# Where each tile's expert block is loaded from: a DRAM copy in place of the resident SBUF copy

## The chip, the cores and the metric

The kernel runs on one NeuronCore of a Trainium2 chip. The metric is the device time of one execution, in microseconds (us). Beside the times there is one profiled execution of the kernel before, with a trace of all engines: PE (matrix products), PEld (its weight loads), DVE (VectorE), ACT (ScalarE), POOL (GpSimd), SP (the queue that issues most transfers), and 16 DMA engines.

## What is computed

One transformer layer on 16 batches of 512 tokens with 128 features: a layer norm, a linear attention with rotary embedding, a 5-tap convolution on v and a gate, a residual; then a second layer norm and a mixture of 8 experts with the two best experts for each token.

```python
x = x + attn(layernorm(x), Wq, Wk, Wv, Wg, Wo, lepe_w, lepe_b)
n = layernorm(x)
top_v, top_i = top_k(softmax(n @ gate_w.T), 2)
for e in range(8):                          # h is 512 wide
    h = silu(n @ w1[e] + b1[e])
    out = out + (h @ w2[e] + b2[e]) * comb_w[..., e:e + 1]
x = x + out
```

## The kernel before

**Attention stage.** A loop over steps of one batch each (lines 1136 to 1216 for DVE, with like loops on PE, ACT and POOL) computes attention, routing and the slot of each token in a list kept for its expert. POOL scatters each token's normalised row twice into `rows_in` in DRAM (line 878). In steps 0 to 3, two experts a step, the raw weights `wraw` are split into a high and a low part so that three single-precision passes give a product of full precision: ACT writes the high part (line 739), DVE the low part (line 1114, semaphore `w_low`). Both parts, the biases and a one-hot code of the expert lie in `wres`, 8 blocks of 128 partitions by 2061 floats (`WBLOCK`, line 42), that is 8244 bytes a partition and 1030.5 KB a block. SP meanwhile loads `x` and the raw weights, and then clears `rows_out` in DRAM in 28 pieces of 1280 KB, three or so a step (line 403, paced by `x2_ready`, line 407).

**Tile stage.** The lists are cut into tiles of 512 rows, 39 at most, each of one expert. For tile t, SP loads 512 rows `xg` from `rows_in` (line 422) and the expert's block into one of three buffers `wst` (line 428). Which expert it is SP reads from a table that was computed on the chip (line 426, `value_load`), since routing decides it. PE computes `up` (four chunks) and `down` (four chunks, two chunks behind), each as three products (lines 489 to 491); ACT applies the silu (844), DVE splits the result again into `hh` and `hl` (1417, 1419). In the middle of tile t-1 (c == 1, line 1423) DVE reads the code in tile t's block (`weights`, lines 1380 to 1389), and so waits for that block's arrival; the split of the next chunk is queued behind this wait. ACT scales the result into `yo` (830) and SP stores it to `rows_out` (435).

**The order on SP** in turn t of its loop (line 452) is: `load_rows(t+1)`, `load_weights(t)`, `store_rows(t-3)`; in turns 5 to 7 also the ends of the lists are filled with zeros (412). In turn 8 (`TABLE_AT`, line 453) it waits for the whole table, for these fills and for all scatters before it goes on.

**Gathers.** POOL gathers the two result rows of each token from `rows_out`, batch by batch (lines 926, 931 and 935, eight of 128 rows for each batch). Before each batch it waits until the tiles that hold its rows are stored (lines 919 to 921). DVE adds them and SP writes the batch out (450).

**A short tail of DVE code in the attention stage.** The table for the first nine tiles is worked out in small pieces (`early_piece`, line 1256), called between links of the routing chain. In steps 11 to 15 each of its five calls begins with a wait for DVE's own counter `tb` (line 1262), whether the call has a piece to do or not.

Of the kernel before, what the change touches and what calls it, by code (L numbers as in the profile page):

```python
# [8 lines left out]
F32 = mybir.dt.float32  # L9
# [5 lines left out]
P = 128  # L15
# [9 lines left out]
E = 8  # L25
# [16 lines left out]
WBLOCK = 2 * WPACK + BPACK  # L42
# [47 lines left out]
def build(nc, x, first, w_proj, second, late, tables_k, table, w_experts, b_experts, out):  # L90


    rows_in = nc.dram_tensor("rows_in", (DUMP * TS + TS, ROW), F32, kind="Internal").ap()
    rows_out = nc.dram_tensor("rows_out", (OUT_ROWS, D), F32, kind="Internal").ap()

    with ExitStack() as ctx:
        def sb(name, shape, dt=F32):
            return ctx.enter_context(nc.sbuf_tensor(name, shape, dt))
# [4 lines left out]
        def sem(name):  # L103
            return ctx.enter_context(nc.semaphore(name))
# [9 lines left out]
        wres = sb("wres", [P, E, WBLOCK], F32R)  # L114
# [143 lines left out]
        def b_part(block, at, n):  # L258
# [15 lines left out]
            tail_set early_read touch_e pos_e key_psum_e cum_psum_e pick_e table_psum_e table_e cum_psum fill_ready tails_in dummy_in tb diag_ready touch_psum pick_ready table_psum table_ready need_ready  # L274
            xg_in0 xg_in1 xg_in2 wst_in0 wst_in1 wst_in2 x_tr xTh_ready xTl_ready wsel_ready wv_ready
            h_psum h_silu h_high h_cast h_low y_psum yT_saved yo_tr yo_ready stored0 stored1 stored2
            clear_in got0_0 got0_1 got0_2 got0_3 got0_4 got0_5 got0_6 got0_7 got0_8
            got1_0 got1_1 got1_2 got1_3 got1_4 got1_5 got1_6 got1_7 got1_8 first_added combined out_in""".split()
        s = {n: sem(n) for n in names}

        def after(eng, name, n, alone=False):


            if n <= 0:
                return
            eng.wait_ge(s[name], n)
            if alone:
                eng.nop(nofuse=True)
# [81 lines left out]
        def _(sp):  # L370
# [31 lines left out]
            def clear(n):  # L402
                sp.dma_start(pieces[:, n * CLEAR:(n + 1) * CLEAR].rearrange("p (n w) -> p n w", w=TSUB * D),
                             zeros.unsqueeze(1).to_broadcast([P, CLEAR // (TSUB * D), TSUB * D])).then_inc(s["clear_in"], 16)

            for n in range(N_CLEAR):
                after(sp, "x2_ready", n * 10 // N_CLEAR + 2)
                clear(n)
# [16 lines left out]
            def load_weights(t):  # L425
                e = sp.value_load((texp_e if t < N_EARLY else texp)[0:1, t:t + 1], min_val=0, max_val=E - 1)
                after(sp, "yT_saved", t - NBUF + 1)
                sp.dma_start(wst[t % NBUF][:].bitcast(F32),
                             wres[:, bass.ds(e, 1), :].rearrange("p a w -> p (a w)").bitcast(F32)
                             ).then_inc(s[f"wst_in{t % NBUF}"], 16)  # L430

            def store_rows(t):
# [2 lines left out]
                sp.dma_start(rows_out[bass.ds(r, TS), :].rearrange("(p j) w -> p j w", p=P), yo[t % NBUF][:]  # L435
                             ).then_inc(s[f"stored{t % NBUF}"], 16)

            sp.wait_ge(s["w_low"], E)
            sp.wait_ge(s["bres_in"], 16)
            sp.wait_ge(s["clear_in"], N_CLEAR * 16)  # L440
            sp.wait_ge(s["table_e"], 2)
            scattered(EARLY_FROM)
            for name in ("conv_psum", "k_sin", "vtok_ready", "ks_masked", "q_rot"):
                sp.wait_ge(s[name], NB)
            load_weights(0)
            load_rows(0)

# [4 lines left out]
            for t in range(LAST_STEP + 1):  # L452
                if t == TABLE_AT:
                    load_weights(t)
                    store_rows(t - NBUF)
                    sp.wait_ge(s["table_ready"], 3)
                    sp.wait_ge(s["tails_in"], E * 16)
                    sp.wait_ge(s["dummy_in"], 16)
                    scattered(NB)
                    load_rows(t + 1)  # L460
                else:
                    if real(t + 1):
                        load_rows(t + 1)
                    if real(t) and t > 0:
                        load_weights(t)
                    if real(t - NBUF):
                        store_rows(t - NBUF)
                if t == TAILS_AT:
                    sp.wait_ge(s["fill_ready"], 1)
                if TAILS_AT <= t < TAILS_AT + TAILS_IN:  # L470
                    for e in range((t - TAILS_AT) * E // TAILS_IN, (t - TAILS_AT + 1) * E // TAILS_IN):
                        fill_end(e)
                if added(t - 2) is not None:
                    leave(added(t - 2))
# [471 lines left out]
        def _(dve):  # L946
# [61 lines left out]
            def chain(n, i=NB, par=0):  # L1008

                done = [n]  # L1010

                def link(ins, between=None):

                    done[0] = done[0] + 1
                    ins.then_inc(s["rt"], 1)
                    if between is not None and i < NB:
                        if between < 4 * SUB:
                            statistic(i, par, between)
                        else:
                            early_piece(i, between - 4 * SUB)  # L1020
                    after(dve, "rt", done[0])
                return link
# [195 lines left out]
            tb = [0]  # L1218
# [37 lines left out]
            def early_piece(i, k):  # L1256

                def piece(ins):
                    tb[0] += 1
                    ins.then_inc(s["tb"], 1)  # L1260

                after(dve, "tb", tb[0])
                at, n = (i - EARLY_AT, k), EARLY_FROM
                if at == (-1, 0):
                    dve.wait_ge(s["table_in"], 16)
                    nc.vector.tensor_copy(val16[:], entry_val)
                if at == (0, 0):
                    dve.wait_ge(s["early_read"], 1)
                    piece(nc.vector.tensor_reduce(cum[:, 0:n], cum_sel[:, 0:n, :], AX_X, ALU.add))
                if at == (0, 1):  # L1270
                    piece(nc.vector.tensor_scalar(touched16[:, 0:n], cum[:, 0:n], entry_from, None, ALU.is_gt))
                if at == (0, 2):
                    piece(nc.vector.tensor_scalar(valid[:], cum[:, n - 1:n], entry_from, float(TS), ALU.subtract, ALU.is_ge))
                if at == (0, 3):
                    piece(nc.vector.tensor_reduce(n_touched[:], touched16[:, 0:n], AX_X, ALU.add))
                if at == (0, 4):
                    piece(nc.vector.tensor_tensor(n_touched[:], n_touched[:], valid[:], ALU.mult))
                if at == (1, 0):
                    piece(nc.vector.scalar_tensor_tensor(key[:], n_touched[:], float(RE), entry_no, ALU.mult, ALU.subtract))
                if at == (1, 1):  # L1280
                    nc.vector.tensor_scalar(diag16[:], idn, n_touched[:], None, ALU.mult).then_inc(s["touch_e"], 1)
                if at == (2, 0):
                    dve.wait_ge(s["early_read"], 2)
                    piece(nc.vector.tensor_scalar(ahead[:], key_row[:], key[:], None, ALU.is_gt))
                if at == (2, 1):
                    piece(nc.vector.tensor_reduce(pos[:], ahead[:], AX_X, ALU.add))
                if at == (2, 2):
                    nc.vector.tensor_scalar(pick16[:, 0:N_EARLY], tile_no[:, 0:N_EARLY], pos[:], valid[:], ALU.is_equal, ALU.mult
                                            ).then_inc(s["pick_e"], 1)
                if at == (2, 3):  # L1290
                    piece(nc.vector.tensor_scalar(rest[:], pos[:], float(N_EARLY), None, ALU.is_lt))
                if at == (2, 4):
                    piece(nc.vector.tensor_tensor(sel[:], rest[:], valid[:], ALU.mult))
                if at == (3, 0):
                    piece(nc.vector.tensor_scalar(rest[:], sel[:], -1.0, 1.0, ALU.mult, ALU.add))
# [217 lines left out]
```

## Time and profile before

| what | us |
|---|---|
| median of 3 runs | 562.88 (561.9 to 564.76) |
| the profiled execution | 565.81 |
| its span in the trace | 564.0 |
| attention stage, up to the first block load | 0 to about 257 |
| first tile's first product to the last gather's issue | 274.6 to 556.8 |

The span is what the trace covers; 1.8 us of the profiled execution lie around it. Busy times are sums over the span, and stages have different limits, so the rows below are taken stage by stage.

### The profile page before, as it was taken

The page shows a single profiled execution, that of the slowest core. Times are in us where ns is not written, and L with a number is a line of the kernel's source. Part 1 is how long each engine was busy: PE and PEld are TensorE (multiplying, and loading weights), DVE is VectorE, ACT ScalarE, POOL GpSimd, SP SyncE. Part 2 cuts the span into 40 slices and gives each one's busy share as a digit, 9 for nine tenths or more (in the row PEclk, how much of TensorE's full clock was granted, in tenths as well). Part 3 has the DMA queues.
Part 4 walks back from the last instruction along what each step waited for, and adds up shares of the span by engine and source line. Part 5 has one row for each costly group of instructions (what it writes and reads, how often), then busy time and mean ns, then how long its engine had stood idle before and what let it go on. Part 6 is the DMA issues. An engine that isn't in the chain of part 4 may idle for free. (4 is left out here: it accounts for less than half of the span.)

```text
span 564.0 us, 10550 instructions
## 1 busy us (share of the span) xinstructions
PE 509.0 (90%) x2917; PEld 412.1 (73%) x2917; DVE 456.6 (81%) x1398; ACT 306.4 (54%) x671; POOL 365.4 (65%) x318
## 2 busy tenths in 40 slices
PE   1999899999998999997889999999999999999960
PEld 1787698878777877885667667888878877877740
DVE  5677978999998999896677877888878888888870
ACT  2534434443433434423587867777766776777750
POOL 2433267777777877778710720688888888887773
PEclk9999969999999999997599999999999999999995
DMA  8624985885888861016436897799988999999843
GB/s 268 206 76 136 362 299 189 291 290 193 290 287 314 315 227 42 32 37 243 148 119 220 292 323 273 269 285 279 283 274 282 289 303 331 311 312 311 290 139 90
DMA packets 65322, 134.22 MB, mean 238 GB/s; under 512 B 8176, under 2 KB 24944, under 8 KB 60272
## 3 DMA queue, kind: packets, MB, share of 16 engines
q1 hardware_dynamic: 51696, 116.23, 58.1%
q0 software_dynamic: 13568, 17.32, 13.2%
q8 instruction: 24, 0.39, 0.3%
q14 instruction: 34, 0.28, 0.2%
HBM read 29.83 MB, written 62.54 MB: 164 GB/s over the span
## 5 line engine op out<-in xcount | busy, mean ns | idle before, releaser
L878 POOL DMA_INDIRECT rows_in<-yrow,slots x128 | 125.5, 980 | 72.7 <-DVE slots L1094 39.9
L1419 DVE TENSOR_TENSOR hl<-hf,hh 128x512 fp32r<-128x512 f32 x156 | 108.5, 697 | 8.4 <-ACT hh L848 3.5
L844 ACT ACTIVATE hf<-qp,wst 128x512 f32<-128x512 f32 x104 | 72.1, 693 | 36.9 <-PE qp L491 30.1
L935 POOL DMA_INDIRECT xres<-rows_out,slots x48 | 78.9, 1643 | 14.6 <-issue 14.6
L1417 DVE CAST hh<-hf 128x512 fp32r<-128x512 f32 x144 | 64.7, 450 | 22.9 <-ACT hf L844 22.6
L926 POOL DMA_INDIRECT yrow<-rows_out,slots x40 | 41.1, 1028 | 38.9 <-DMA rows_out<-yo 27.0
L744 ACT ACTIVATE yrow<-xres,nb,rs 128x128 f32<-128x128 f32 x64 | 26.4, 482 | 52.0 <-DVE nb L1103 52.0
L886 POOL TENSOR_TENSOR rs<-ve,half 128x8 f32<-128x8 f32 x20 | 35.9, 1793 | 23.2 <-DVE ve L990 22.9
L844 ACT ACTIVATE hf<-kvp,wst 128x512 f32<-128x512 f32 x52 | 36.1, 693 | 21.8 <-PE kvp L491 20.3
L489 PE MATMUL qp<-xT_h,wst 128*128 128x512 f32 x104 | 45.7, 440 | 2.3 <-DVE xT_l L1377 1.8
L830 ACT ACTIVATE yo<-gate_wo,wv 128x128 f32<-128x128 f32 x156 | 44.3, 372 | 1.1 <-PE gate_wo L484 1.1
L491 PE MATMUL qp<-xT_l,wst 128*128 128x512 f32 x104 | 41.5, 399 | 0.0
L490 PE MATMUL qp<-xT_h,wst 128*128 128x512 f32 x104 | 41.3, 397 | 0.0
L489 PE MATMUL kv<-hh,wst 128*128 128x512 f32 x76 | 31.3, 411 | 4.6 <-DVE hl L1419 4.5
L744 ACT ACTIVATE xn<-xres,nb,rs 128x128 f32<-128x128 f32 x64 | 26.4, 485 | 14.7 <-DVE nb L1103 14.7
L489 PE MATMUL kvp<-hh,wst 128*128 128x512 f32 x80 | 32.5, 407 | 1.5 <-DVE hl L1419 1.1
L489 PE MATMUL conv<-xnT_h,wconv_h 128*128 128x512 f32 x80 | 31.9, 399 | 1.2 <-DVE oT L1202 1.2
L491 PE MATMUL kvp<-hl,wst 128*128 128x512 f32 x80 | 31.6, 395 | 0.0
L490 PE MATMUL kvp<-hh,wst 128*128 128x512 f32 x80 | 31.6, 395 | 0.0
L490 PE MATMUL conv<-xnT_h,wconv_l 128*128 128x512 f32 x80 | 31.6, 395 | 0.0
L491 PE MATMUL conv<-xnT_l,wconv_h 128*128 128x512 f32 x80 | 31.6, 395 | 0.0
L926 POOL DMA_INDIRECT more_got<-rows_out,slots x24 | 26.4, 1098 | 7.3 <-issue 7.3
(224 smaller groups left out, 1440.5 us busy)
## 6 DMA issues: line engine op xcount, KB each, us to landing
wst<-wres SPq DMA_DIRECT2D x39, 1030.5 KB, 5.1
rows_out<-tail SPq DMA_DIRECT2D x28, 1280.0 KB, 9.6
xg<-rows_in SPq DMA_DIRECT2D x39, 272.0 KB, 3.5
rows_out<-yo SPq DMA_DIRECT2D x39, 256.0 KB, 3.0
wraw<-in_w_experts SPq DMA_DIRECT2D x8, 512.0 KB, 4.3
out_x<-xres SPq DMA_DIRECT2D x16, 256.0 KB
rows_in<-tail SPq DMA_DIRECT2D x9, 272.0 KB, 3.2
rows_in<-yrow,slots POOLq DMA_INDIRECT x128, 5.1
```

The lines of the kernel that those rows point to most:

```text
L489: nc.tensor.matmul(dst, w_h, r_h, start=first, stop=False)
L490: nc.tensor.matmul(dst, w_l, r_h, start=False, stop=False)
L491: third = nc.tensor.matmul(dst, w_h, r_l, start=False, stop=last)
L744: last = nc.scalar.activation(dst[:, j, 0:D], xres[:, x_batch * SUB + j, :], ACT.Identity, bias=nb[o][:, at + j:at + j + 1], scale=rs[o][: ...
L830: last = nc.scalar.activation(yo[t % NBUF][:, j, :], TY[:, j * D:(j + 1) * D], ACT.Copy, scale=wv[t % NBUF][:, j:j + 1])
L844: nc.scalar.activation(hf[n % N_H][:], hbank(t, c), ACT.Silu, bias=b_part(wst[t % NBUF], c, 1)).then_inc(s["h_silu"], 1)
L878: nc.gpsimd.indirect_dma_start(rows_in, bass.IndirectOffsetOnAxis(ap=slots[:, f, k, j:j + 1], axis=0), rows_of(f)[:, j, :], None).then_inc ...
L886: nc.gpsimd.tensor_tensor(rs[par][:], ve[:], half[:], ALU.pow).then_inc(s["ln_rs"], 1)
L926: nc.gpsimd.indirect_dma_start(got[b % N_GOT][:, j, :], None, rows_out, bass.IndirectOffsetOnAxis(ap=slots[:, b, 1, j:j + 1], axis=0)).the ...
L935: nc.gpsimd.indirect_dma_start(xres[:, b * SUB + j, :], None, rows_out, bass.IndirectOffsetOnAxis(ap=slots[:, b, 0, j:j + 1], axis=0), com ...
L1417: nc.vector.tensor_copy(hh[n % N_H][:], hf[n % N_H][:]).then_inc(s["h_high"], 1)
L1419: nc.vector.tensor_tensor(hl[n % N_H][:], hf[n % N_H][:], hh[n % N_H][:].bitcast(F32), ALU.subtract).then_inc(s["h_low"], 1)
```

## The change

A tensor `halves_out` in DRAM holds a copy of the eight blocks. After the loads of `x`, and before the clears, SP writes each block there as soon as it is split. Each tile's block is then loaded from `halves_out`. Before the first load, SP waits for these eight writes in place of its two waits for the split. The second edit leaves out the wait for `tb` in the calls of `early_piece` that have no piece to do (12 of the 25 calls of steps 11 to 15).

```diff
+    halves_out = nc.dram_tensor("halves_out", (E, P, WBLOCK), F32, kind="Internal").ap()
...
+            sp.wait_ge(s["bres_in"], 16)
+            for e in range(E):
+                after(sp, "w_low", e + 1)
+                sp.dma_start(halves_out[e], wres[:, e, :].bitcast(F32)).then_inc(s["halves_in"], 16)
+
             for n in range(N_CLEAR):
                 after(sp, "x2_ready", n * 10 // N_CLEAR + 2)
                 clear(n)
...
                 sp.dma_start(wst[t % NBUF][:].bitcast(F32),
-                             wres[:, bass.ds(e, 1), :].rearrange("p a w -> p (a w)").bitcast(F32)
+                             halves_out[bass.ds(e, 1)].rearrange("a p w -> p (a w)")
                              ).then_inc(s[f"wst_in{t % NBUF}"], 16)
...
-            sp.wait_ge(s["w_low"], E)
-            sp.wait_ge(s["bres_in"], 16)
+            sp.wait_ge(s["halves_in"], E * 16)
             sp.wait_ge(s["clear_in"], N_CLEAR * 16)
...
-                after(dve, "tb", tb[0])
                 at, n = (i - EARLY_AT, k), EARLY_FROM
+                if k < {-1: 1, 0: 5, 1: 2, 2: 5, 3: 1}.get(at[0], 0):
+                    after(dve, "tb", tb[0])
```

## Rows read from the trace of the kernel before

**Rows 1.** The page's head: busy us of each engine, share of span, instructions.
```profile
span 564.0 us, 10550 instructions
PE 509.0 (90%) x2917; PEld 412.1 (73%) x2917; DVE 456.6 (81%) x1398; ACT 306.4 (54%) x671; POOL 365.4 (65%) x318
```

**Rows 2.** Timeline of POOL: start, us, instruction, [idle before it <- what ended that].
```profile
328.32 0.96 POOL L878 DMA_INDIRECT rows_in<-yrow,slots  x1 [0.30 <-issue]
356.31 0.98 POOL L926 DMA_INDIRECT yrow<-rows_out,slots  x1 [27.03 <-DMA rows_out<-yo]
357.60 0.96 POOL L926 DMA_INDIRECT yrow<-rows_out,slots  x1 [0.30 <-issue]
...
555.90 0.94 POOL L931 DMA_INDIRECT first_got<-rows_out,slots  x1 [0.30 <-issue]
```

**Rows 3.** Chain that ended last, in order of time: start, us, what.
```profile
329.71 3.33 DMA rows_in<-tail
...
337.00 6.05 DMA wst<-wres
343.07 0.20 DVE wsel L1384
...
407.87 7.77 DMA wst<-wres
```

**Rows 4.** Timeline of SP, first loads and the ninth tile's store.
```profile
337.00 0.50 SPq L428 DMA_DIRECT2D wst<-wres  x1
353.37 0.37 SPq L435 DMA_DIRECT2D rows_out<-yo  x1
401.40 0.50 SPq L428 DMA_DIRECT2D wst<-wres  x1
```

**Rows 5.** Waits from 318 to 356.3: who waited for whom, total us, times, longest.
```profile
DVE wsel L1384 <- DMA wst<-wres: 5.2, 3, 2.9
PE kv L489 <- DVE hl L1419: 1.2, 2, 0.8
PE kvp L489 <- DVE hl L1419: 0.8, 2, 0.6
PE qp L489 <- DMA wst<-wres: 0.5, 1, 0.5
```

**Rows 6.** Stretches: length, busy us (count) of each engine, clock, DMA share, GB/s.
```profile
301.60:303.40 1.80, 1.80 (x36) 1.65 (x34) 1.41 (x3) 0.85 (x2) 0.00 (x0) 1.00 0.41 155
303.60:305.40 1.80, 1.80 (x9) 1.16 (x7) 0.95 (x4) 1.77 (x4) 0.00 (x0) 1.00 0.59 155
290.30:294.70 4.40, 4.40 (x24) 3.46 (x23) 3.89 (x13) 2.96 (x8) 0.00 (x0) 1.00 0.62 234
23.50:27.50 4.00, 3.02 (x16) 2.06 (x14) 2.27 (x7) 1.65 (x4) 1.27 (x1) 1.00 0.81 255
55.00:70.00 15.00, 12.84 (x91) 10.59 (x89) 14.19 (x55) 6.86 (x16) 2.96 (x3) 1.00 1.04 362
70.00:100.00 30.00, 29.87 (x172) 25.86 (x172) 24.47 (x100) 11.33 (x30) 20.46 (x19) 0.83 0.71 249
100.00:150.00 50.00, 48.02 (x350) 40.02 (x348) 45.99 (x187) 18.97 (x51) 39.62 (x37) 1.00 0.78 273
150.00:200.00 50.00, 47.37 (x337) 39.80 (x338) 45.89 (x185) 19.70 (x53) 38.18 (x36) 1.00 0.79 277
420.00:480.00 60.00, 59.31 (x291) 47.65 (x290) 50.92 (x106) 44.03 (x91) 49.30 (x36) 1.00 0.96 296
356.30:545.00 188.70, 185.41 (x904) 148.65 (x902) 158.84 (x323) 138.09 (x285) 152.73 (x119) 1.00 0.91 286
```

**Rows 7.** Timeline of DVE around two arrivals of a block.
```profile
407.48 0.18 DVE L1384 TENSOR_TENSOR wsel<-xg,wst 128x32 f32<-128x32 f32 x1
...
415.66 0.19 DVE L1384 TENSOR_TENSOR wsel<-xg,wst 128x32 f32<-128x32 f32 x1 [1.64 <-DMA wst<-wres]
```

**Rows 8.** The chain again, where POOL's queue passes its last waits for stores.
```profile
541.67 1.23 POOLq L96
...
547.16 0.94 POOL more_got L926
```

**Rows 9.** SP's own waits: total us, times, longest.
```profile
SPq L444 <- PE conv L491: 53.2, 1, 53.2
```

**Rows 10.** DMA issues by line: engine, count, KB each, median us to landing.
```profile
wst<-wres SPq DMA_DIRECT2D x39, 1030.5 KB, 5.1
xg<-rows_in SPq DMA_DIRECT2D x39, 272.0 KB, 3.5
```

**Rows 11.** Timeline of DVE: the residual, once in each step, in four steps.
```profile
121.36 0.68 DVE L1109 TENSOR_TENSOR xres<-gate_wo,xres 128x512 f32<-128x512 f32 x1
136.70 0.68 DVE L1109 TENSOR_TENSOR xres<-gate_wo,xres 128x512 f32<-128x512 f32 x1
...
198.57 0.68 DVE L1109 TENSOR_TENSOR xres<-gate_wo,xres 128x512 f32<-128x512 f32 x1
213.93 0.68 DVE L1109 TENSOR_TENSOR xres<-gate_wo,xres 128x512 f32<-128x512 f32 x1
```

More of the change, by code:

```diff
@@ L276, in build @@
             h_psum h_silu h_high h_cast h_low y_psum yT_saved yo_tr yo_ready stored0 stored1 stored2
-            clear_in got0_0 got0_1 got0_2 got0_3 got0_4 got0_5 got0_6 got0_7 got0_8
+            clear_in halves_in got0_0 got0_1 got0_2 got0_3 got0_4 got0_5 got0_6 got0_7 got0_8
             got1_0 got1_1 got1_2 got1_3 got1_4 got1_5 got1_6 got1_7 got1_8 first_added combined out_in""".split()
```

## The prediction, made before the change was run

> **What bounds the kernel now.** The page's head comes first [rows 1]: PE is busy for 90% of 564.0 us and DVE for 81%, which suggests a kernel bound by PE. The timeline of POOL says otherwise for the last third [rows 2]. POOL's first gather starts at 356.31 after 27.03 us of waiting for a store of results; from there 128 gathers follow with 0.30 us between them, and the last starts at 555.90. Not one of them waits for anything but issue. So from 356.31 on the end is fixed by POOL's own work: 556.8 less 356.3 is 200.5 us, and the last addition and store make the rest to 564.0.
>
> What set 356.31? The store that released it is that of the ninth tile, issued at 353.37 [rows 4], some 3 us before. Followed backwards in the chain, that tile's pace came from its block load [rows 3]: SP waited 3.33 us for the fills, issued the load at 337.00, it took 6.05 us to land, and DVE, which had reached its wait, went on at 343.07. So this one load lies on the path. In the 38 us before the first gather DVE waited 5.2 us for blocks in three places, but PE sat idle behind them for only 1.2, 0.8 and 0.5 us, 2.5 us in all [rows 5]. That is the most that faster loads can give here.
>
> After 356.31 the loads matter only if PE falls behind POOL. PE is busy 185.41 of 188.70 us there [rows 6]. How far ahead it runs is read where POOL's queue passes its last wait: it is through at 541.67 + 1.23 = 542.90, and the batch's first gather starts at 547.16 [rows 8]. The slack is about 4.3 us. In a usual tile the load issued at 401.40 [rows 4] is needed at 407.48 [rows 7], 6.1 us later, against a median landing of 5.1 [rows 10]: 1.0 us to spare.
>
> **The change, part by part.** *The eight writes.* They add 8 x 1030.5 KB = 8.44 MB, issued between about 55 and 69 us, when the clears begin. At the 362 GB/s of the stretch 55 to 70 [rows 6] that is 23.3 us of the DMA engines. The first three clears move behind the last split, some 13 us later, and everything behind is pushed on. The engines have idle share to take it: 0.29 x 30 + 0.22 x 50 + 0.21 x 50 = 30.2 us up to 200 us [rows 6]. Then SP waits 53.2 us for the last convolution before the first block load in any case [rows 9]. I cost the writes at nothing; this wait is the cover, and without it they would cost up to 23.3 us. POOL's scatters share the engines in that stretch and land later, but their rows are reused only five steps on, 77 us at 15.34 a step [rows 11]. No compute engine waits for a write to DRAM there. The wait for the splits queues only clears behind it on SP.
>
> *The source of the 39 loads.* Count, bytes, order and destination stay. The trace has no load of this size from DRAM, so I bound it by pairs of nearly equal bytes [rows 6]. A result store, read from SBUF, occupied the engines for 0.41 x 1.80 = 0.74 us; a load of `xg`, read from DRAM, for 0.59 x 1.80 = 1.06 us, both at 155 GB/s x 1.80 = 0.28 MB. The difference is 0.32 us a transfer. At about 1 MB, one block copied within SBUF took 0.62 x 4.40 = 2.73 us, and two raw weight loads from DRAM took 0.81 x 4.00 = 3.24 us, 0.51 more for two transfers, 0.26 each. So reading DRAM adds about 0.3 us per transfer, if it is a start-up cost. If it grew with bytes instead, 3.24 / 2.73 gives 19%, or 0.5 us a block. A gain is not excluded either: reading and writing the same memory may be what stretches landings to 6.05 and 7.77 us under load [rows 3]. Ends: -1 us (the 6.05 us load back at the usual 5.1) and +1.7 (every load as late as the latest, 7.77 against 6.05). I take +0.3, the value that two pairs of rows agree on. Issue time on SP may move by 0.15 us, the difference between 0.50 and the 0.35 or so of the other transfers [rows 4]; I take 0.
>
> Here a rule of the Trainium skill speaks against the change: "SBUF — State Buffer", section "Summary: rules for kernel authors", would estimate transfers between DRAM and SBUF at about 358 GB/s and those within SBUF at 436. By that estimate a block would take 2.95 us instead of 2.42, and the sum would get +0.5 instead of +0.3. The trace's pairs have the same sign and a smaller size.
>
> On the path: the load at 337.00 lands 0.3 us later, DVE goes on 0.3 later, PE, the ninth store and the first gather follow: +0.3 us. The two late loads before it don't add to that, since SP's chain up to 337.00 doesn't wait for PE and DVE's later wait swallows what they lose. After 356.31 the usual 1.0 us to spare covers 0.3; in the late tiles PE may lose 0.3 us each, ten of them 3 us, inside the slack of 4.3. Cost there: 0.
>
> *The twelve waits.* A step with three such empty calls took 213.93 - 198.57 = 15.36 us, one without any 136.70 - 121.36 = 15.34 [rows 11]. The waits were long met when DVE came to them; they hide under the chain's own links. Cost and gain 0, at most 12 x 0.01 = 0.1 us.
>
> *Sum.* 564.0 + 0 + 0.3 + 0 = 564.3 us of span, 566.1 with the 1.8 us around it. The profiled execution lies 2.9 us above the median of 562.88, so the forecast against the median is 563.2.
>
> **The rivals.** *A, the DMA engines fill up (slower).* The share is 0.96 from 420 to 480 and 0.91 over the stage [rows 6]. If the extra grows with bytes and is 0.5 us a load, nine loads in 60 us add 4.5 us or 0.08, to 1.04, the most that any stretch shows (55 to 70). Then loads queue behind the rows and results. It decides where a usual landing passes 6.1 us. Price: the load of 7.77 us cost DVE a wait of 1.64 [rows 3, 7], of which I take 0.9 on PE, a little over half. Ten of the 28 tiles after the ninth losing 0.9 each is 9 us, less 4.3 of slack is 4.7; the first gather is late by 7.77 - 6.05 = 1.7. In all +6.4, or 569.3 us. For it: the share is near its ceiling and the pairs say DRAM is slower. Against it: the pairs of very different size show the same 0.3, so a start-up cost is likelier, and 0.3 x 9 takes the share only to 1.00. Sentences of a page bear on this: the Trainium skill, "HBM Reference", section "Latency", gives an access as 0.2 us on average and 2 us at high load. By that estimate a loaded block would land up to 1.8 us later, past 6.1; no run here shows such a latency, and `xg`, read from DRAM all through the loaded stage, lands at a median of 3.5 us.
>
> *B, SBUF is relieved (faster).* Blocks land at least 1 us sooner, all 2.5 us of PE's idle time before the first gather go, and POOL's gathers, 0.98 and 0.94 us at a quiet moment [rows 2] and longer at others, shrink a little: 1.5 us over 128 of them. In all -4, 558.9 us. For it: the block is the largest transfer and is both read from and written to SBUF. Against it: bytes into SBUF stay the same, and both pairs say that reading DRAM costs more, not less.
>
> *C, only the start counts.* The writes or the splits delay the tile stage. The 23.3 us would have to outlast both the 30.2 us of idle share and the 53.2 us of waiting; even twice 23.3 us, less 30.2, leaves 16.4, which the wait covers. To cost 3 us (566 us in all) the writes would have to take 30.2 + 53.2 + 3 = 86 us of the engines, 3.7 times the estimate. I give it 0.02.
>
> **How the numbers follow.** A measurement of this kernel can tell about 0.5%, 2.8 us, from no change. The forecast, a small shift within that, has 0.55; A has 0.26; B has 0.17; C 0.02. A and C count as slower, B as faster: 0.17 faster, 0.55 same, 0.28 slower. The range goes from B's price, rounded, to A's: 559.0 to 569.3. What lies outside is A with more tiles stalled, or B with more than the idle time to give.
>
> **What would show it.** In the profile after, `wst<-halves_out` should land at a median of about 5.4 us; the first gather should start within 1 us of 356.3, still after a wait for the ninth store; the gathers should follow without waits. The clears should end near 200 us and SP still wait tens of us at line 444. Steps of the attention stage should keep 15.34 us. A would show as a median landing over 6 us, a DMA share of 1.0 or more, and POOL waiting for stores after its first gather. B would show as landings of 4 us and a gather start before 354. A gather start moved by more than 3 us either way, with the same landing, would make my path wrong.

## The result, and the profile after

The changed kernel takes 571.49 us (median of 9 runs, 569.59 to 577.67) against 562.77 for the kernel before (10 runs): a ratio of 1.0161, 95% interval 1.0124 to 1.0197. It is slower by 1.6%, outside my range by 2 us and on the side that I gave 0.28.

The profiled execution took 573.12 us, with a span of 571.3, 7.3 more than before. The page's head [rows 1] has the engines as they were, but for PE and its weight loads; PE is busy for 8.5 us more with the same 2917 matmuls: they took longer, and there were no more of them. Part of that is a lower granted clock (below); the rest is not assigned.

```profile
span 571.3 us, 10588 instructions
...
PE 517.5 (91%) x2917; PEld 416.4 (73%) x2917; DVE 456.4 (80%) x1398; ACT 307.0 (54%) x671; POOL 364.8 (64%) x318
```

The page's list of DMA issues (KB each, median us to landing) shows where the change is felt: a block lands after 7.2 us where it took 5.1 [rows 10], the row loads beside it after 4.1 where they took 3.5, and the result stores after 4.1 where they took 3.0 (the last line is the kernel before).

```profile
wst<-halves_out SPq DMA_DIRECT2D x39, 1030.5 KB, 7.2
...
xg<-rows_in SPq DMA_DIRECT2D x39, 272.0 KB, 4.1
rows_out<-yo SPq DMA_DIRECT2D x39, 256.0 KB, 4.1
```

```profile
rows_out<-yo SPq DMA_DIRECT2D x39, 256.0 KB, 3.0
```

The waits (total us, times, longest) name who feels it: DVE, at its product of rows and code, 31.8 us over the whole kernel, where the kernel before has 13.5 (first line).

```profile
DVE wsel L1384 <- DMA wst<-wres: 13.5, 13, 2.9
```

```profile
DVE wsel L1391 <- DMA wst<-halves_out: 31.8, 20, 5.0
...
POOL yrow L932 <- issue: 15.6, 38, 4.4
...
PE kv L495 <- DVE hl L1426: 5.0, 7, 1.3
...
PE kvp L495 <- DVE hl L1426: 4.7, 9, 0.8
...
PE qp L495 <- DMA wst<-halves_out: 4.3, 4, 2.6
```

In the timeline of POOL (start, us, instruction, idle before it) the first gather begins at 359.92, where it began at 356.31 [rows 2]. The gathers no longer follow without a break: at 521.86 POOL has stood for 4.36 us, in its queue's wait for stores ahead of a batch. The last gather begins at 563.01.

```profile
359.92 1.40 POOL L932 DMA_INDIRECT yrow<-rows_out,slots  x1 [28.70 <-DMA rows_out<-yo]
...
521.86 1.42 POOL L932 DMA_INDIRECT yrow<-rows_out,slots  x1 [4.36 <-issue]
...
563.01 0.97 POOL L937 DMA_INDIRECT first_got<-rows_out,slots  x1 [0.30 <-issue]
```

The stretches (length, busy us and count of each engine, clock, DMA share, GB/s) answer to [rows 6]. From 420 to 480 the DMA share is 0.96 as before, but the engines move 277 GB/s in place of 296, and PE is busy 56.23 us instead of 59.31. The last line is the first block loaded while the engines are otherwise quiet: 0.69 x 4.35 = 3.0 us of the engines, against 2.73 before.

```profile
420.00:480.00 60.00, 56.23 (x270) 44.00 (x269) 46.78 (x96) 41.31 (x84) 49.03 (x37) 1.00 0.96 277
356.30:545.00 188.70, 177.81 (x848) 140.10 (x847) 146.73 (x301) 129.82 (x266) 146.59 (x114) 0.99 0.93 277
318.00:337.00 19.00, 15.72 (x65) 11.04 (x64) 11.51 (x29) 11.60 (x24) 10.18 (x11) 0.91 0.95 326
292.05:296.40 4.35, 4.35 (x24) 3.42 (x23) 3.86 (x13) 2.92 (x8) 0.00 (x0) 1.00 0.69 243
```

The chain that ended last had 5% of the span in DMA before, 4% of it block loads (first line, by engine); now block loads are 15%, eleven of 6.71 to 8.72 us, of which the first three follow. Behind the one of 324.50 PE itself is released, and its first products there take 0.43 us where they take 0.24 later in the chain: the granted clock, 0.91 on average over 318 to 337, was at the lower of its two levels for a while after PE had stood idle for 2.6 us.

```profile
PE 21%; POOL 8%; DMA 5%; issue 4%; SPq 3%; POOLq 2%; DVE 1%; ACT 1%; ACTq 0%; DVEq 0%
```

```profile
PE 20%; DMA 15%; DVE 4%; issue 3%; SPq 2%; ACT 2%; DVEq 0%; ACTq 0%
```

```profile
324.50 7.94 DMA wst<-halves_out
332.48 0.79 PE qp L495
333.27 0.43 PE qp L496
...
339.80 6.71 DMA wst<-halves_out
...
348.85 0.24 PE kvp L497
...
366.05 8.33 DMA wst<-halves_out
```

**Where the 7.3 us are.** 1.7 lie before 42 us: the first residual is at 41.0 and was at 39.3. Then 1.9 come up to the first gather (3.6 late in all). 3.5 lie between the first gather and the last (203.1 us, before 199.6). The remaining 0.2 are the tail. These are the parts of one profile: experiment 9 finds the same end again, and not the same parts.

### The profile page after: what moved, and what is told of

It is laid out like the page before. It is cut to its first block and busy times, and to the rows that moved or that the text cites. A ratio compares the mean times of both kernels' runs of the same rounds, so it can differ in the third digit from the quotient of the medians.

```text
span 571.3 us, 10588 instructions
## 1 busy us (share of the span) xinstructions
PE 517.5 (91%) x2917; PEld 416.4 (73%) x2917; DVE 456.4 (80%) x1398; ACT 307.0 (54%) x671; POOL 364.8 (64%) x318
## 5 line engine op out<-in xcount | busy, mean ns | idle before, releaser
L495 PE MATMUL kvp<-hh,wst 128*128 128x512 f32 x80 | 33.5, 419 | 5.0 <-DVE hl L1426 4.7
L1391 DVE TENSOR_TENSOR wsel<-xg,wst 128x32 f32<-128x32 f32 x39 | 7.4, 191 | 32.0 <-DMA wst<-halves_out 31.8
L496 PE MATMUL kvp<-hh,wst 128*128 128x512 f32 x80 | 32.1, 401 | 0.0
L905 POOL TENSOR_TENSOR ktok<-k_c,k_s 128x512 f32<-128x512 f32 x16 | 20.7, 1293 | 17.3 <-DVE k_s L1201 17.0
## 6 DMA issues: line engine op xcount, KB each, us to landing
halves_out<-wres SPq DMA_DIRECT2D x8, 1030.5 KB, 13.5
```

The source lines that it names most:

```text
L495: nc.tensor.matmul(dst, w_h, r_h, start=first, stop=False)
L496: nc.tensor.matmul(dst, w_l, r_h, start=False, stop=False)
```

## The experiments

Ratios are against the kernel before on the same chip, which took 564.4 to 565.7 us there.

**1. The writes alone.** Blocks come from SBUF again and the waits on `tb` are back; the eight writes and the wait for them stay.

```diff
-                             halves_out[bass.ds(e, 1)].rearrange("a p w -> p (a w)")
+                             wres[:, bass.ds(e, 1), :].rearrange("p a w -> p (a w)").bitcast(F32)
```

> Edit: of the change only the eight writes to DRAM and the wait for them stay; the tiles load their block from SBUF again and the twelve waits are back. Theory 1 (the source of the loads costs the time: under load a block read from DRAM lands at 7.2 us instead of 5.1): about 563 us, within 2 us of before, and block landings back at a median of 5.1 us. Rival (the writes cost it: they push the clears back, and the start of the tile stage with them): 567 us or more, first block load issued 2 us later or more.

Measured: 565.95 us, ratio 1.0011 (0.9984 to 1.0039). DVE's waits for blocks are those of the kernel before.

```profile
DVE wsel L1390 <- DMA wst<-wres: 13.9, 17, 2.9
```

The writes cost nothing, as the prediction's first step has it.

**2. The twelve waits back**, the rest as changed.

```diff
+                after(dve, "tb", tb[0])
                 at, n = (i - EARLY_AT, k), EARLY_FROM
-                if k < {-1: 1, 0: 5, 1: 2, 2: 5, 3: 1}.get(at[0], 0):
-                    after(dve, "tb", tb[0])
```

> Edit: the changed kernel with the twelve waits put back. Theory 1: 571 us as the changed kernel, landings 7.2 us. Rival (the order of DVE's chain moved with the waits): 568 us or less, and attention steps that differ by more than 0.1 us.

Measured: 572.63 us, ratio 1.0139 (1.0078 to 1.0199), the changed kernel's within the intervals. So the source of the loads is what costs.

**3. Rows in memory padded**, so that each begins 8448 bytes after the last, not 8244.

```diff
+WROW = 2112
...
-    halves_out = nc.dram_tensor("halves_out", (E, P, WBLOCK), F32, kind="Internal").ap()
+    halves_out = nc.dram_tensor("halves_out", (E, P, WROW), F32, kind="Internal").ap()
...
```

> Edit: the rows of the DRAM copy start every 8448 bytes (33 x 256) in place of 8244; as many bytes are moved. Theory 1: no difference, 571 us, landings near 7.2 us. Rival (rows that start off a multiple of 256 bytes are what makes DRAM reads late): landings of 5.5 us or less and 565 us or less.

Measured: 571.24 us, ratio 1.0107 (1.0024 to 1.019), landing 7.5 us, DVE's waits 31.4 us. Rows that start off a multiple of 256 bytes are not the cause.

**4 and 5. DVE's product moved behind the tile's last chunk**, in the changed kernel and in the kernel before. It uses the next tile's block; before, it stood after the second chunk, and all of DVE's later work queued behind its wait.

```diff
                     if c == 1 and real(t + 1):
                         x_low(t + 1)
+                    if c == FC - 1 and real(t + 1):
                         weights(t + 1)
```

> Edit: the changed kernel, but DVE takes the next tile's one-hot code (and so waits for the next block) at the end of a tile (c == 3) in place of its middle (c == 1). Theory 1 with DVE's early wait as the link between a late block and PE: the wait comes some 3 us later, landings stay near 7 us, DVE's waits for blocks fall from 31.8 us to under 10, and the time to 562 to 566 us. Rival (PE itself needs the block that early): PE waits for blocks instead, more than 10 us in all, and 569 us or more.

> Edit: the kernel before, but DVE takes the next tile's one-hot code at the end of a tile (c == 3) in place of its middle. If late blocks on the way to the ninth tile cost the kernel before at most the 2.5 us of PE's idle time that the prediction read there: first gather at 354 to 356 us, time 560 to 563 us. Rival (the gathers' start is set by SP's chain, not by DVE's wait): no difference, 563 to 565 us.

Measured: 567.25 us for the changed kernel with the move, ratio 1.0036 (1.0005 to 1.0068), and 560.61 for the kernel before with it, 0.993 (0.9904 to 0.9955). The waits of the first:

```profile
PEld qp L495 <- DMA wst<-halves_out: 13.5, 12, 2.2
...
PE qp L495 <- DMA wst<-halves_out: 10.7, 12, 1.9
...
DVE wsel L1391 <- DMA wst<-halves_out: 1.1, 3, 0.5
```

and of the second:

```profile
PEld qp L489 <- DMA wst<-wres: 3.0, 3, 1.8
...
PE qp L489 <- DMA wst<-wres: 2.2, 2, 1.5
```

The loads of the first land at 7.6 us still, and its time lies between what the two sides had expected. The move gives the changed kernel 5.4 us (567.25 against 572.63 in experiment 2, on the same chip) and the kernel before 4.3 (560.61 against 564.87). In the profiles 1.8 of the 5.4 lie before 42 us, where experiment 2 has the lower clock and experiment 4 has not (first residual at 40.96 and at 39.13), which the move does not touch. So the move gives either kernel about as much, and closes little of the gap between them: without DVE's early wait PE waits for the block itself, 10.7 us in `qp` where blocks from SBUF cost 2.2.

**6 and 7. No gathers**, with blocks from memory and from SBUF, one execution each.

```diff
-            for b in range(NB):
-                gather(b)
...
-                nc.vector.tensor_tensor(batch(xres, b), batch(xres, b), got[b % N_GOT], ALU.add
+                nc.vector.tensor_tensor(batch(xres, b), batch(xres, b), batch(xres, b), ALU.add).then_inc(s["combined"], 1)
```

> Edit: the changed kernel with the gathers and DVE's waits for them left out; DVE adds each batch to itself, so the output holds no expert results. Theory 1a (a block read from DRAM lands late because POOL's gathers, which read DRAM too, run on the same engines): after 360 us landings fall to 5.2 us or less. Rival 1b (any other traffic on the queue does it: rows, results, the load's own start in each engine): landings stay at 6.5 us or more.

> Edit: the kernel before with the same parts left out, as the other half of the pair. Landings from SBUF at 4.8 to 5.0 us by both theories; it gives the rate of the tiles without gathers, and so the time by which PE would end alone, about 550 us of span.

Measured: 552.23 us from memory, with a landing of 5.9; 549.6 from SBUF, with 4.8. Their lists of DMA issues, memory first:

```profile
wst<-halves_out SPq DMA_DIRECT2D x39, 1030.5 KB, 5.9
```

```profile
wst<-wres SPq DMA_DIRECT2D x39, 1030.5 KB, 4.8
```

So the gathers are part of it: blocks from memory are 1.1 us later without them and 2.1 with them, and the gap in time is 2.6 us instead of 8.7. (Both profiles here have the full clock before 42 us, so 7.0 is the fairer figure to set beside 2.6.) The landing of 5.9 lies between the two expectations, 5.2 and 6.5.

**8. Every other tile**: odd tiles load from memory, even ones from SBUF. One execution.

> Edit: the changed kernel, where odd tiles load their block from DRAM and even ones from SBUF, so both kinds of load meet the same traffic in one run. Theory 1 (the lateness belongs to the load that reads DRAM): odd tiles land near 7.2 us, even ones near 5.1 us, and the time is 565 to 569 us. Rival (the whole queue is slower once DRAM is read more, whatever a load reads): both kinds land within 0.5 us of each other.

Measured: 569.48 us. DMA issues and waits:

```profile
wst<-wres SPq DMA_DIRECT2D x20, 1030.5 KB, 5.7
wst<-halves_out SPq DMA_DIRECT2D x19, 1030.5 KB, 6.8
```

```profile
DVE wsel L1396 <- DMA wst<-halves_out: 21.9, 10, 6.5
...
DVE wsel L1396 <- DMA wst<-wres: 4.4, 4, 1.5
```

From 357 to 520 us, the landings (minimum, median, maximum) of the odd tiles' loads from memory, then of the even tiles' from SBUF:

```profile
DMA to landing us min/median/max: 5.6/7.0/8.1
```

```profile
DMA to landing us min/median/max: 5.2/6.3/7.6
```

The load that reads memory is the later one and takes most of the waiting, 21.9 of 26.3 us; but it makes its neighbours from SBUF later too. The two kinds are 0.7 us apart, which neither expectation had (2.1, or under 0.5).

**9. The changed kernel again**, unedited.

> The changed kernel profiled a second time, nothing edited, to see which of its numbers recur. If the 1.7 us that it was late by its first residual (40.98 against 39.31 us) come from a TensorE clock that sits at its lower level for a while by chance, the granted clock in 20 to 42 us and the first residual will vary between profiles and can be those of the kernel before here (first residual near 39.3). The landings of the blocks under the gathers (6.5 to 8.4 us), the 3.4 to 3.7 us that the stretch from the first gather to the last is longer, and POOL's wait for stores after its first gather recur if they belong to the change.

Measured: 572.92 us, landing 7.6, DVE's waits 34.3 us. The low clock before 42 us is there again (windows, clock third from the end):

```profile
20.00:30.00 10.00, 9.02 (x47) 7.04 (x47) 6.51 (x17) 4.48 (x10) 3.29 (x3) 0.92 0.34 114
30.00:42.00 12.00, 11.87 (x67) 9.78 (x66) 8.89 (x23) 5.45 (x11) 5.23 (x3) 0.93 0.27 89
```

The last gather begins where it did (562.94, and 563.01 in the first profile), but the first one at 363.57 in place of 359.92. So 199.4 us lie between them, not 203.1, and POOL's longest stand for stores in between is 0.69 us. I had expected the longer stretch and that wait to recur; the late end does, and its division at the first gather does not.

```profile
363.57 1.17 POOL L932 DMA_INDIRECT yrow<-rows_out,slots  x1 [32.42 <-DMA rows_out<-yo]
...
562.94 1.02 POOL L937 DMA_INDIRECT first_got<-rows_out,slots  x1 [0.30 <-issue]
```

**10 and 11. Each block in two transfers** of 64 partitions, in the changed kernel and (with `wres` as the source) in the kernel before, one execution each.

```diff
...
+                for h in (0, P // 2):
+                    sp.dma_start(wst[t % NBUF][h:h + P // 2, :].bitcast(F32),
+                                 halves_out[bass.ds(e, 1), h:h + P // 2].rearrange("a p w -> p (a w)")
...
```

> The changed kernel with each block loaded by two transfers of 64 partitions, so the same bytes from the same memory with twice the start-ups. Theory 1, a block from memory is late because each transfer that reads memory has slow first packets on every DMA engine, and these queue behind the gathers': two starts to a block make it later still, usual landing of the second half 8 us or more after the issue of the first, and the time 573 us or more. Theory 2, the lateness is one of bytes in flight, whatever number of transfers carries them: landing of the pair 7.2 us as before, time 570 to 573. If two transfers run beside each other on the engines and cover each other's starts, the pair lands earlier than 7 us and the time falls below 569.

> The kernel before with the same split, from SBUF. By theory 1 a second start costs little here, since a transfer out of SBUF starts fast: pair landing 5.1 to 5.4 us, time 562 to 565. By theory 2 the same. A landing that rises here by as much as in the split of the changed kernel would say that the cost of a second transfer is that of its issue and not of the memory.

Measured: 613.1 and 616.59 us, far from what either theory expected of the kernel before. Here is the first quiet block of the split kernel before: 0.83 x 5.75 = 4.8 us of the engines for what took 2.73 in one transfer.

```profile
291.45:297.20 5.75, 5.75 (x30) 4.56 (x29) 4.87 (x15) 4.33 (x10) 0.00 (x0) 1.00 0.83 181
```

A transfer of 64 partitions is slow from either source, and that swamps the question of start-ups: this pair doesn't decide it. The Trainium skill, "DMA: Bandwidth & Descriptors", section "Rules for kernel authors", advises against transfers to two halves of the partitions because they share the same engines and go one after the other; the trace agrees that nothing is won, and the runs show a loss besides: 52 us in the kernel before, 40 in the changed one.

**12 and 13. A fourth block buffer.** Once the blocks are in memory, the first expert's place in the SBUF copy is free, and becomes the fourth buffer. Each load is then issued one step earlier, on the same event. The second kernel also moves DVE's product, as in 4.

```diff
+NW = 4
...
-        wst = [sb(f"wst{i}", [P, WBLOCK], F32R) for i in range(NBUF)]
+        wst = [sb(f"wst{i}", [P, WBLOCK], F32R) for i in range(NBUF)] + [wres[:, 0, :]]
...
-                after(sp, "yT_saved", t - NBUF + 1)
+                after(sp, "yT_saved", t - NW + 1)
...
-                    if real(t) and t > 0:
-                        load_weights(t)
+                    if real(t + 1):
+                        load_weights(t + 1)
```

> The changed kernel with a fourth block buffer: once the blocks are written to memory, the first expert's place in the resident SBUF copy is free, and serves as it. Each block load is issued one step of the loop earlier, on the same event as the load before it was, so it has one tile (about 6 us) more to land. (The biases and codes go from the inputs straight to the blocks in memory, in one transfer as before.) Theory 1, late landing is all that the change costs: the waits for blocks after the first few tiles go to under 3 us in all, and the time falls by the 3.7 us lost after the first gather and the 1.8 before it, to 564 to 567, and further by up to the 4.3 us that the waits of the kernel before were worth, to 560 to 563. Theory 2, the reads of memory take the DMA engines' time from the gathers, the stores and the row loads as well: no wait for a block is left, waits for rows, stores and gathered rows take their place, and the time stays at 568 or more.

> The same with DVE's product of rows and code moved behind the tile's last chunk, as in the two kernels where it was moved before. Theory 1: with the block landed a tile ahead the move has nothing left to give, and the time is within 1 us of that of the four buffers alone. Theory 2: the same time as the changed kernel with the move alone, 567, or more. Against the kernel before with the move (560.6) this says whether blocks from memory with one buffer more beat blocks from SBUF with three.

Measured: 561.71 us, ratio 0.9936 (0.9911 to 0.9961), and with the move 562.15, 0.9954 (0.9932 to 0.9976). In the first, loads land as late as ever and hardly anybody waits for them (DMA issues, the 30 into the three old buffers; waits; windows; POOL):

```profile
wst<-halves_out SPq DMA_DIRECT2D x30, 1030.5 KB, 7.9
```

```profile
DVE wsel L1392 <- DMA wst<-halves_out: 2.2, 1, 2.2
...
PEld qp L496 <- DMA wst<-halves_out: 0.5, 1, 0.5
```

```profile
356.30:420.00 63.70, 63.70 (x317) 52.25 (x316) 53.45 (x108) 47.63 (x100) 51.81 (x40) 1.00 0.95 281
420.00:480.00 60.00, 60.00 (x300) 49.27 (x299) 53.80 (x111) 44.42 (x92) 48.71 (x38) 1.00 1.02 311
```

```profile
356.00 1.44 POOL L933 DMA_INDIRECT yrow<-rows_out,slots  x1 [26.16 <-DMA rows_out<-yo]
...
551.96 0.94 POOL L938 DMA_INDIRECT first_got<-rows_out,slots  x1 [0.30 <-issue]
```

PE is busy all the time from 356.30 to 480, and the gathers take 196.0 us from first to last. Theory 1 holds: but for the clock before 42 us, which is full here, the late landing is the way by which the change costs time, and once nobody waits for it the kernel is, within the intervals, as fast as the kernel before with its own waits moved out of the way (experiment 5, 0.993). What a fourth buffer would give with blocks from SBUF no run shows: there the first expert's place is not free. The DMA engines take the same blocks, rows and gathers faster (311 GB/s) once nobody stalls for them, so the 277 GB/s of the changed kernel were a symptom and no ceiling. Moving DVE's product adds nothing on top, as that theory expected.

**14. The kernel before again.**

> The kernel before, profiled again with nothing edited. If the stretch of lower TensorE clock in 20 to 42 us comes and goes by itself, it may show here (granted clock 0.89 to 0.95 there and the first residual near 41.0 us); if it belongs to what the change does, it does not (1.00 in both windows, first residual 39.3 us). Landings of the blocks stay at 5.1 us.

Measured: 562.48 us, landing 5.5. The clock before 42 us is full:

```profile
20.00:30.00 10.00, 8.96 (x56) 7.14 (x56) 6.85 (x17) 3.86 (x8) 2.92 (x2) 1.00 0.33 109
30.00:42.00 12.00, 11.91 (x70) 9.43 (x69) 8.97 (x25) 5.45 (x11) 5.24 (x3) 1.00 0.28 89
```

## Why the prediction was wrong

**The writes, the start of the tile stage, the twelve waits: right.** Experiments 1 and 2 put both edits within the noise. SP still waits 53.1 us for the last convolution [rows 9]. Rival C is out.

**"Reading DRAM adds about 0.3 us per transfer": right where it was read, wrong where it was used.** In a quiet moment the block took 3.0 - 2.73 = 0.3 us more of the engines, and landed in 4.8 us, as a block from SBUF does. From 356 on, landings ran from 6.5 to 8.4 us, where the kernel before had 4.7 to 6.4. I took the pairs of [rows 6] from stretches with a DMA share of 0.41 to 0.81 and carried them to one of 0.91 to 0.96. The failed step is this: "After 356.31 the usual 1.0 us to spare covers 0.3 [...] Cost there: 0." The extra was 2.1 us at the median, seven times the term of the sum, and above the 1.7 that I had kept as its upper end. A load usually needed after 6.1 us came after 7.2.

**What that cost, and a slack that I misread.** The entry of 541.67 in [rows 8], from which I had a slack of 4.3 us, is no wait for stores: it is the drain at the end of POOL's queue. The last wait for stores is passed at 535.3 in the kernel before (line 921; 535.5 in experiment 14), 11.9 us ahead of the last batch's first gather at 547.16.

```profile
L96 POOLq DRAIN  x1: 22102/22102/22102, 541.7 to 541.7; - x1
```

```profile
L921 POOLq EVENT_SEMAPHORE  x12: 17/17/17, 503.1 to 535.3; - x12
```

In the changed kernel the same wait (line 927) is passed at 553.0, and the gather follows at 553.80.

```profile
L927 POOLq EVENT_SEMAPHORE  x15: 17/17/17, 497.5 to 553.0; - x15
```

```profile
553.80 0.94 POOL L932 DMA_INDIRECT more_got<-rows_out,slots  x1 [0.55 <-issue]
```

So the tiles fell 17.7 us behind, 3.6 of it before the first gather and 14.1 after it, where I had allowed at most 3. POOL's lead took up 11.1 of the 14.1 (11.9 less the 0.8 from wait to gather), and 3.0 came through, 3.5 by the last gather. The lead was larger than I had read, and the loss larger still; at the end the gathers wait for the tiles, and POOL's own work no longer fixes the time. In experiment 9 the last wait is passed at 552.4: 7.3 us are lost before the first gather there, 9.8 after it, and POOL's lead covers the 9.8.

To this come the 1.9 us up to the first gather, for which I had 0.3. Those loads lie on the path, as I had said, and PE lost clock behind a long stall among them (0.91 from 318 to 337).

**Rival A was the right mechanism with too small a chance.** Of its three signs two came: landings over 6 us, and POOL waiting for stores after its first gather. The third, a share of 1.0 or more, did not: it stayed at 0.96, and in experiment 12, where no tile is slowed by a late load, it is 1.02 at no cost. With three buffers a load is issued only when the tile three back is done, so a late landing delays the next issue. I had set a rising share as A's condition and found it unlikely, and so gave A 0.26. Lateness needs no full engines. Its price, 569.3, was 2 us short, and that near by luck: it had 9 us lost, 4.3 of slack and 1.7 at the first gather, where the profile has 14.1, 11.1 and 3.6.

A page had pointed there: by the Trainium skill, "HBM Reference", section "Latency", an access goes from 0.2 us on average to 2 us at high load. The blocks' extra, nothing in the quiet and 2.1 us under load, has that size; `xg`, also read from memory, was only 0.6 later than before, and the result stores, which read SBUF, 1.1, so no run here shows that the access latency is the reason. The other rule, the Trainium skill's in "SBUF — State Buffer", section "Summary: rules for kernel authors", gave 0.5 us a block, by its rates; the trace has 0.3 of engine time, and landings that no rate explains.

**Rival B is out:** no block came sooner than the quiet ones' 4.8 us.

**What stays open.** Why a block from memory lands 2 us later beside the gathers, and 1.1 later without them, was not settled; experiments 10 and 11 were to tell start-ups from bytes and failed at it. Nor was the low clock before 42 us: it showed in both profiles of the changed kernel, in experiments 2, 3, 8 and 10, and in experiment 11, which has neither the writes nor the new source; it did not show in experiments 4, 6, 12 and 13, which have both. So these edits are neither needed for it nor enough, though the 1.7 us stand in the profile's 7.3.

## What to carry to other kernels

A price read from quiet rows holds for a quiet stretch: before a transfer's source is changed, look at how much of its landing time is to spare where the DMA engines are busiest, and ask what a landing 2 us later would do there. If a landing becomes later but the data is known early, issue it earlier: one more buffer, here in SBUF that the change itself had freed, turned 1.6% slower into 0.6% faster. Before a wait is used as the measure of a slack, check in the kernel's source that its line is that wait. And look where in an engine's queue a wait stands: moving one small operation that waited for the next tile's block to the end of the tile gained 0.7% in the kernel before, without any change to the DMAs.

## What the runs showed of the hardware that was not expected

- The same 1 MB block lands after 4.8 us from memory and from SBUF alike when the engines are quiet, and after 7.2 and 5.1 us over all tiles of the two kernels, at the same DMA share of 0.96 from 420 to 480.
- Two transfers of 64 partitions took 4.8 us of the DMA engines for a block that one of 128 partitions moves in 2.73, and cost the whole kernel 40 to 52 us, whichever memory the block came from.
- Padding the rows in memory from 8244 to 8448 bytes changed neither time (571.24 and 571.49 us) nor landing (7.5 and 7.2) by more than they vary.
